# Layer 1 of a two-layer graph network: edges left in dst order, node rows spread by one-hot matmuls, sums added at src by accumulating scatters

### What is the reference?

```python
def layer0(x, a, e16, e4, src, dst):            # 192 weights of an edge
    w0, w1, w2, w3 = split(silu(e16 @ Wfc1) @ Wfc2)
    f0, f1 = x0 @ Wl1_0 * a, x1 @ Wl1_1 * a
    e0, e1 = f0[src], f1[src]
    msg = [w0*e0*sh0, w3*dot(e1, sh1), w1*e0*sh1, w2*e1*sh0]
    return sc + alpha * linear(segment_mean(msg, dst))
def layer1(x, e3, e64, src, dst):               # 224 weights of an edge
    rhat = e3 / norm(e3); sh1 = sqrt(3) * rhat
    w0, w1, w2, w3, w4 = split(relu(e64 @ W_fc1) @ W_fc2)
    xs, xv = (s @ W_nl0)[dst], (v @ W_nl1)[dst]
    tp = [w0*xs, w3*dot(xv, sh1), w1*xs*sh1, w2*xv, w4*cross(xv, sh1)]   # 480 numbers of an edge
    agg = segment_sum(tp, src) / 32
    return gated(linear(agg) + skip)
x = layernorm(x + layer0(...)); x = layernorm(x + layer1(...))
```

### Which lines change?

Layer 1 keeps the order of `dst`. The ranking by `src`, the moves and `ordered1` go; `edge_attr_64` is copied to `ordered64` by plain DMAs. In layer 1 the rows of a tile's nodes come from one block, so the block is loaded (`xblk`) and spread to the edges by a one-hot matmul (`hotT`, `px`). Messages of one tile with equal `src` are summed by a 128x128 equality matrix (`same`, `pp`), four extra columns tell which of them is the first, and the 128 sums of a tile are added to an HBM table by an indirect DMA with an add (`send`); the others go to a dump row. Each of the four tiles of a step has its own table, and a tile's scatter waits for the one before it in that table. At the end the four tables are read back and folded. In layer 0 a product (`tu`) goes from VectorE to ScalarE.

```diff
+        ordered64 = nc.dram_tensor("ordered64", (E + STEP, EF), F32).ap()
+        ids = nc.dram_tensor("ids", (E + STEP, 2), I16).ap()
+        sums = [nc.dram_tensor(f"sums{t}", (N + DUMP, MW), F32).ap() for t in range(T)]
...
-                def moves(m, v, n):
-                    if not before(m, SL):
-                        sp.wait_ge(s_row1[v], n * (16 * SC))
-                    sp.dma_start(in64[:, v, :, :].rearrange("p c w -> p (c w)"),
-                                 d64[:, bass.ds(m * (SC * 64), SC * 64)]).then_inc(s_load1[v], 16)
-                    sp.dma_start(inmeta[:, v, :, :].rearrange("p c w -> p (c w)"),
-                                 meta_d[:, bass.ds(m * (SC * META), SC * META)]).then_inc(s_load1[v], 16)
-                    sp.dma_start(inplace[:, v, :], place_d[:, bass.ds(m * SC, SC)]).then_inc(s_load1[v], 16)
...
+            def edge_loads(s, u, turn):
+                if is_step(s):
+                    if not before(s, DEEP):
+                        sp.wait_ge(ef_turned, s - (DEEP - 1))
+                    sp.sem_inc(passed[0], 1)
+                    for h in range(PARTS):
+                        first = sp.value_load(start_i[0:1, bass.ds(s * PARTS + h, 1)], min_val=0, max_val=E)
+                        sp.dma_start(ef[:, u % DEEP, h, :],
+                                     flat64[bass.ds(first * EF, n1)].rearrange("(p w) -> p w", p=128)).then_inc(ef_in[u % DEEP], 16)
...
+                    for h in range(PARTS):
+                        first = sp.value_load(start_i[0:1, bass.ds(s2 * PARTS + h, 1)], min_val=0, max_val=E)
+                        sp.dma_start(idb[:, d, h, :],
+                                     flat_ids[bass.ds(first * 2, PIECE * 2)].unsqueeze(0).to_broadcast([128, PIECE * 2])).then_inc(ids_in[d], 16)
+                        off = sp.value_load(accoff_i[0:1, bass.ds(s2 * PARTS + h, 1)], min_val=0, max_val=(NB - 1) * MW)
+                        sp.dma_start(xblk[:, d, h, :],
+                                     table1[bass.ds(off * (TSTRIDE // MW), TB)].rearrange("(p w) -> p w", p=BN)).then_inc(xblk_in[d], 16)
...
+            def fetch(g):
+                for t in range(T):
+                    if not before(g, 1):
+                        sp.wait_ge(folded, g * 3 - (2 if t == 0 else 1 if t == 2 else 0))
+                    sp.dma_start(got[:, t, :, :],
+                                 sums[t][0:N, :].rearrange("(b p) f -> p b f", p=BN)[:, bass.ds(g * GB, GB), :]).then_inc(got_in[t], 16)
...
-                def moves(m, v, n):
-                    pool.wait_ge(s_made1, m + 1)
-                    for c in range(SC):
-                        pool.indirect_dma_start(ordered[1][0:E, :],
-                                                bass.IndirectOffsetOnAxis(ap=inplace[:, v, c:c + 1], axis=0),
-                                                row1[:, v, c, :], None).then_inc(s_row1[v], 16)
...
+            def send(s, u, turn):
+                pool.wait_ge(placed, s + 1)
+                for t in range(T):
+                    if not before(s, 1):
+                        pool.wait_ge(landed[t], s * 16)
...
+                    pool.indirect_dma_start(sums[t], bass.IndirectOffsetOnAxis(ap=where[:, u % DEEP, t:t + 1], axis=0),
+                                            agg[:, u % DEEP, t, 0:MW], None, compute_op=ALU.add).then_inc(landed[t], 16)
...
+                    for t in range(T):
+                        last = mm(px[:, t, 0:F], hotT[:, u2 % 2, t, :], xblk[:, d, t % 2, :])
+                    last.then_inc(expanded, 1)
...
+                    mm(pp[:, t % 2, :], same[:, u4 % 2, t, :], msg1[:, u4 % DEEP, t, :]).then_inc(summed, 1)
...
+                    for t in range(T):
+                        sh0 = rows[:, u3, t * ROWW + SH4:t * ROWW + SH4 + 1]
+                        last = nc.scalar.activation(tu[:, b3, t, :], pw[:, b3, t, 0:96], ACT.Copy, scale=sh0)
+                    last.then_inc(weighed, 1)
...
+                def scale(t):
+                    if not is_step(s2):
+                        return
+                    if t == 0:
+                        act.wait_ge(xcopied, s2 + 1)
+                        if not before(s2, 2):
+                            act.wait_ge(mixed, s2 - 1)
+                    for m in range(3):
+                        last = nc.scalar.activation(gsh[:, u2 % 2, t, m * F:(m + 1) * F], xs[:, u2 % 2, t, :], ACT.Copy,
+                                                    scale=sh_r[:, bass.ds(s2 * (T * 3) + (t * 3 + m), 1)])
+                    if t == T - 1:
+                        last.then_inc(scaled, 1)
...
+                def take(t):
+                    if not is_step(s4):
+                        return
+                    act.wait_ge(summed, s4 * T + (t + 1))
+                    if not before(s4, DEEP):
+                        act.wait_ge(landed[t], s4 * 16 - (DEEP - 1) * 16)
+                    nc.scalar.copy(agg[:, u4 % DEEP, t, :], pp[:, t % 2, :]).then_inc(taken, 1)
+                if is_step(s2):
+                    act.wait_ge(expanded, s2 + 1)
+                    if not before(s2, 2):
+                        act.wait_ge(opened, s2 - 1)
+                    nc.scalar.copy(xs[:, u2 % 2, :, :], px[:, :, 0:F]).then_inc(xcopied, 1)
...
+                    dve.wait_ge(summed, s4 * T + T)
+                    if not before(s4, DEEP):
+                        dve.wait_ge(landed[T - 1], s4 * 16 - (DEEP - 1) * 16)
+                    cp(agg[:, d4, T - 1, :], pp[:, (T - 1) % 2, :]).then_inc(taken_last, 1)
...
+                    there = idb[:, d, :, :].rearrange("p h (e j w) -> p h j e w", j=2, w=2)[:, :, :, :, 0]
+                    here = src_f[:, bass.ds(s2 * T, T)].rearrange("p (j h) -> p h j", j=2).unsqueeze(3).to_broadcast([128, PARTS, 2, TILE])
+                    tt(same[:, b, :, :].rearrange("p (j h) e -> p h j e", j=2), there, here, ALU.is_equal).then_inc(matched, 1)
...
+                    there = idb[0:BN, d, :, :].rearrange("p h (e j w) -> p h j e w", j=2, w=2)[:, :, :, :, 1]
+                    node = blk125[0:BN, bass.ds(s * PARTS, PARTS)].unsqueeze(2).unsqueeze(3).to_broadcast([BN, PARTS, 2, TILE])
+                    tt(hotT[:, u % 2, :, :].rearrange("p (j h) e -> p h j e", j=2), there, node, ALU.is_equal).then_inc(spread, 1)
...
+                    tt(dup[:, :, :], agg[:, d4, :, MW:MC], thresh[:, :].unsqueeze(1).to_broadcast([128, T, CODES]),
+                       ALU.is_ge).then_inc(checked, 1)
...
+                    nc.vector.tensor_reduce(later[:, :], dup[:, :, :], AX.X, ALU.max).then_inc(checked, 1)
...
+                    stt(where[:, u4 % DEEP, :], later[:, :], lane[:, 0:1], src_f[:, bass.ds(s4 * T, T)],
+                        ALU.mult, ALU.max).then_inc(placed, 1)
...
+                for a, n in ((0, 1), (2, 2)):
+                    for t in (a, a + 1):
+                        dve.wait_ge(got_in[t], g * 16 + 16)
+                    tt(got[:, a + 1, :, :], got[:, a + 1, :, :], got[:, a, :, :], ALU.add).then_inc(folded, 1)
...
-                            tt(tu[:, :, :], Wt[:, :, 0:96], R[:, :, 16:17].to_broadcast([128, T, 96]), ALU.mult).then_inc(P, 1)
```

More of the change, by code:

```diff
@@ L24 @@
 STEP = T * TILE
[L27 to L31, removed]
+PARTS = 2
+PIECE = STEP // PARTS
+NSTEP = -(-(NB + (E - NB) // PIECE) // PARTS)
+NPIECE = NSTEP * PARTS
 UN = 8
 SL = 4
+UL = 6
+DEEP = 3
 CH = 40
 NCH = EC // CH
[L36 to L42, removed]
 MW = 480
+CODES = 4
+MC = MW + CODES
 CNT = 448
 PW = 256
+XW = 176
 SIDE = 192
@@ L48 @@
 EPS = 1e-5
+NONE = 2 * N
+TB = BN * F
+TSTRIDE = -(-TB // MW) * MW
+DUMP = 128
 assert NB * BN == N and EP * EC == E and NCH * CH == EC and NCH % 2 == 0
[L50 to L59, removed]
+assert NSTEP % SL == 0 and NPIECE <= 512 and NCH == 4 * NG and GB == NB // NG and NONE < 2 ** 15
+ROWW = 25
+EF = 64
+SH4, SH3, IDX, KEY = 16, 20, 23, 24
 KEEP = (F, SIDE)
-OPS = (9, 10)
+OPS = 8
 FIN = (13, 9)
@@ L147, in gnn_kernel, with cut @@
         hT = sb("hT", [128, 2, 2, 128])
-        msg = sb("msg", [128, 2, T, MW])
-        hot = sb("hot", [128, 2, T, BN])
         kl = sb("kl", [128, T])
-        tu = sb("tu", [128, T, 96])
-        tq = sb("tq", [128, T, S])
         ta = sb("ta", [128, T, 3 * V])
         td = sb("td", [128, T, V])
[L155 to L171, removed]
+        dup = sb("dup", [128, T, CODES])
+        later = sb("later", [128, T])
+        where = sb("where", [128, DEEP, T], I32)
+        one = sb("one", [128, 5400])
+        two = sb("two", [128, 4016])
+        def cut(whole, at_, rows_, *shape):
             n = 1
@@ new lines, in gnn_kernel @@
+        gath = cut(one, 0, 128, SL, T * F)
+        hot = cut(one, 2560, 128, 2, T, BN)
+        tu = cut(one, 3560, 128, 2, T, 96)
+        tq = cut(one, 4328, 128, T, S)
+        rows = cut(one, 4584, 128, UN, T * ROWW)
+        msg = cut(two, 0, 128, 2, T, MC)
+        same = cut(one, 0, 128, 2, T, TILE)
+        hotT = cut(one, 1024, BN, 2, T, TILE)
```

(177 more changed lines are left out.)

901 lines of the change are left out of this document (438 added, 463 removed).

### Where does the old version spend its time?

How to read it: one execution, slowest core, us unless ns; L and a number is a source line. 1 busy time by engine, 2 the same in 40 slices (tenths; PEclk the granted TensorE clock), 3 DMA queues, 4 the chain that set the end, 5 groups by cost and what they waited for, 6 DMA issues and landing times.

```text
span 3871.9 us, 57665 instructions
## 1 busy us (share of the span) xinstructions
PE 2675.6 (69%) x9702; PEld 1480.7 (38%) x9702; DVE 2540.4 (66%) x5675; ACT 1429.4 (37%) x4836; POOL 2754.2 (71%) x2495
## 2 busy tenths in 40 slices
PE   2326555665655556666666667667999999999986
PEld 1223223332323223333333334554444444444446
DVE  7924444444444444566666665216999999999984
ACT  4321111111111111011111111226888888888874
POOL 0317777777777777777777777776777777777760
PEclk9997877777777877788888787557999999999995
DMA  2332222222222222222222224223333333333350
GB/s 76 112 101 59 58 57 60 56 60 56 59 58 57 59 56 61 60 62 61 60 63 60 60 62 51 55 56 79 87 88 89 88 88 88 88 88 88 88 65 21
DMA packets 351967, 265.07 MB, mean 68 GB/s; under 512 B 183431, under 2 KB 313559, under 8 KB 351683
## 3 DMA queue, kind: packets, MB, share of 16 engines
q0 software_dynamic: 118272, 165.35, 19.5%
q1 hardware_dynamic: 226716, 91.94, 10.2%
q10 hardware_dynamic: 6820, 6.40, 0.5%
HBM read 216.79 MB, written 45.79 MB: 68 GB/s over the span
## 4 chain that ended last, share of the span: by engine, by line
POOL 44%; issue 21%; DVE 15%; DMA 5%; DVEq 5%; PE 4%; SPq 3%; ACT 1%; POOLq 1%; ACTq 0%
POOL ordered L520 23%; POOL gath L512 21%; DVE acc L1081 4%; DVEq L1075 3%; DVE msg L1163 3%; DMA msg<-in_edge_attr 2%; PE pa L540 2%; PE pw L540 2%; DVE ta L1158 1%; DVE msg L1161 1%; DMA gath<-table,rows 1%; SPq L412 1%; DVE hot L1155 1%; DVE td L1153 1%; DVE msg L1160 1%
## 5 line engine op out<-in xcount | busy, mean ns | idle before, releaser
L540 PE MATMUL pa<-msg,hot 128*125 128x449 f32 (+1 forms) x3328 | 1745.1, 678 | 867.8 <-DVE msg L1142 800.6
L512 POOL DMA_INDIRECT gath<-table,rows x1664 | 1672.3, 1005 | 588.7 <-issue 488.8
L540 PEld LDWEIGHTS pa<-msg,hot 128*125 128x125 f32 x3328 | 728.0, 230 | 1684.9 <-DVE acc L1081 832.6
L520 POOL DMA_INDIRECT ordered<-gsh x800 | 1034.4, 1293 | 249.8 <-issue 241.1
L794 ACT ACTIVATE gsh<-gath,rows 128x160 f32<-128x160 f32 x2496 | 818.7, 414 | 136.7 <-DVE kl L1121 66.4
L1129 DVE TENSOR_TENSOR tu<-pw,rows 128x384 f32<-128x384 f32 x208 | 116.0, 558 | 895.2 <-DMA gath<-table,rows 882.4
L1081 DVE TENSOR_TENSOR acc<-acc,pa 125x449 f32 (+1 forms) x832 | 534.3, 642 | 18.3 <-PE pa L540 18.2
L746 ACT COPY gsh<-gsh 125x256 f32<-125x256 f32 x200 | 80.8, 404 | 1098.9 <-DMA gsh<-place 1096.4
L540 PE MATMUL pw<-fc,hT 64*128 64x192 f32 (+1 forms) x3328 | 431.2, 358 | 0.0
L540 PEld LDWEIGHTS pw<-fc,hT 64*128 64x128 f32 x3328 | 296.5, 187 | 70.8 <-DVE msg L1163 63.9
L774 ACT COPY efT<-pz 64x128 f32<-64x128 f32 x208 | 53.4, 257 | 694.7 <-PE pz L608 694.6
(11 more groups left out here) (183 smaller groups left out, 2638.3 us busy)
## 6 DMA issues: line engine op xcount, KB each, us to landing
rows<-ordered SPq DMA_DIRECT2D x416, 70.0 KB, 1.9
gath<-table,rows POOLq DMA_INDIRECT x1664
gsh<-in_edge_attr SPq DMA_DIRECT2D x200, 125.0 KB
ordered<-gsh POOLq DMA_INDIRECT x800, 3.0
rows<-ordered SPq DMA_DIRECT2D x416, 22.0 KB
ordered<-msg SPq DMA_DIRECT2D x80, 107.4 KB
msg<-in_edge_attr SPq DMA_DIRECT2D x20, 312.5 KB
gsh<-meta SPq DMA_DIRECT2D x200, 11.7 KB
```

Of the source, the lines that this page charges most:

```text
L512: pool.indirect_dma_start(gath[:, u % SL, t * F:(t + 1) * F], None, table[k], bass.IndirectOffsetOnAxis(ap=i_ap, axis=0)).then_inc(gathere ...
L520: pool.indirect_dma_start(ordered[1][0:E, :], bass.IndirectOffsetOnAxis(ap=inplace[:, v, c:c + 1], axis=0), row1[:, v, c, :], None).then_i ...
L540: return nc.tensor.matmul(o, l, r, start=start, stop=stop)
```

### How fast was the old version?

| what | value |
|---|---|
| median of 3 runs | 3874.01 us |
| the profiled execution: span | 3871.9 us |
| PE, DVE, ACT, POOL busy | 2675.6, 2540.4, 1429.4, 2754.2 us |
| POOL share of the chain that ended last | 44% (L520 23%, L512 21%) |
| DMA: moved, mean rate | 265.07 MB, 68 GB/s |

### What did the forecast say?

VectorE should bound layer 0's loop; layer 1's step was estimated at 8.6 us. The terms, 3874 - 1145 (layer 0 and neighbours) + 680 (layer 1) + 130 (reading tables), gave about 3540 us, range 3200 to 3950.

### What happened to the run time?

Change in run time: +5.3%.

The kernel after takes 4079.43 us (median of 4 runs, 4069.99 to 4090.32) against 3874.94 us: a ratio of 1.0531, with an interval from 1.0507 to 1.0556. The profiled execution's span is 4068.3 us.

| stage | before, us | after, us | difference | the prediction's |
|---|---|---|---|---|
| setup, to layer 0's first sum | 300 | 549 | +249 | -40 |
| layer 0's loop | 2099 | 1183 | -916 | -915 |
| between the layers | 260 | 178 | -82 | -190 |
| layer 1's loop | 1124 | 1855 | +731 | +680 |
| end | 89 | 303 | +214 | +130 |

What follows compares the result with a forecast made beforehand.

Steps and rivals of the forecast that it cites:

- some 40 us of setup: Before layer 0's loop: some 40 us of setup saved, counted in the 1145 us given back by layer 0 and its neighbours.
- the wait for the gathers: Layer 0's loop: VectorE's wait before its first product, 882 us on gathers, goes; 880 us taken off.
- 80 us that stay: Layer 0's loop: waits expected to remain, 80 us subtracted from the saving.
- one product less on VectorE: Layer 0's loop: the product tu leaves VectorE, 115 us taken off.
- 4 us a step for GpSimd and 5.7 for VectorE: Layer 0's loop without the moves: each engine's need per step, VectorE's without tu, so VectorE should bound.
- 8.6 us a step: Layer 1's loop: estimated new step against 5.35 us before, 680 us more.
- the scatters' bytes: Layer 1's loop: four scatters together carry 983 KB a step, which no profile row prices.
- ScalarE's chain with TensorE: Layer 1's loop: ScalarE keeps twelve scalings and gains four copies, about 7.3 us a step, chained with TensorE.
- the drained moves: Between the layers: late moves drained there disappear, 190 of the 300 us taken off.
- reading four tables: End of the kernel: reading four tables (24 MB) back adds about 130 us.
- The way to slower that was named: Layer 1's accumulating scatter: 3 us each tile makes a 12 us step, kernel about 4250 us; slower overall 0.17.

### Why was the prediction wrong?

The kernel got slower by 5.3% because what the new scheme adds costs more than the moves and the reordering did. Layer 0's loop gave back 916 us (2099 to 1183), once GpSimd's queue no longer carried the 800 scatters, and the stage between the layers 82 us. Against that stand 731 us in layer 1's loop, 249 us in the setup and 214 us at the end. What turned a gain into a loss is the setup: with the copy of edge_attr_64 and the clearing of the tables spread over layer 0's loop, and nothing else changed, the kernel took 3835 us, 1% less than before (ratio 0.9896, interval 0.9876 to 0.9915). That is still 295 us above the forecast.

**The setup: the step that failed.** The forecast put it as "with some 40 us of setup" saved, for the ranking by src that goes, and no term held the 24 MB of clearing and the 25.6 MB of copying that ScalarE now issues ahead of its first work in the loop. The four clearing DMAs held ScalarE's queue 118 us and three times 48 us, its first instruction of the loop came at 534 us, and layer 0's first sum at 549 us instead of 300. With that traffic moved into the loop the first sum came at 288 us, so even without it the setup gave back 12 us and not 40. The setup is 289 of the 531 us by which the forecast of the span was off; the rest is 108 us between the layers, 84 us at the end and 51 us in layer 1's loop.

**Layer 0's loop: the right size, in part by luck.** The forecast took 915 us off: the wait for the gathers, less 80 us that stay, and one product less on VectorE; the traces show 916. It reckoned 4 us a step for GpSimd and 5.7 for VectorE, so that VectorE would bound. The step is 5.7 us, but the engines are exchanged: VectorE is busy 1029 of 1183 us, 4.95 us a step, and still waits 149 us for gathers, while GpSimd issues gather behind gather, 1123 ns each in this loop and 0.3 us between two, 5.7 us a step. The forecast left out these 0.3 us, which the page before has as 488.8 us of "issue" before the 1664 gathers.

**Layer 1's loop: nearly the right size, without the mechanism.** The forecast said 8.6 us a step; it is 8.76. It named the scatters' bytes, without a price, and ScalarE's chain with TensorE, at 7.3 us, and did not say how 8.6 comes of them. Two bounds of nearly the same length hold the step. One is that chain: ScalarE copies the spread rows, works through nine scalings and takes two sums before TensorE can go on, 8.66 us for a round in the trace. The other is in no term of the forecast: SyncE's queue, which loads six offsets and issues six DMAs a step and waited 0.7 us of the 1000 from 2400 to 3400 us. With the add taken out of the scatters the queue got slack and the step stayed at 8.72 us; with the chain shortened and the add kept the step stayed at 8.66 us, held by the queue; with both it fell to 8.07 us and the kernel to 3911 us, and SyncE's queue, which never waits there, holds it again. Even then the loop is 1702 us against 1124.

**Between the layers: mis-sized.** The forecast gave 190 of 300 us to the drained moves. The stage fell from 260 to 178 us with no move left in it; TensorE is busy 154 us of those 178, at a granted clock of 0.51, the lower level of 1.2 GHz, as before (0.52).

**The end: mis-sized.** 130 us were forecast for reading four tables, 214 us measured. VectorE waits 219.1 us for the tables. The reads run at about 124 GB/s with the DMA engines a third busy, which makes some 194 us for 24 MB; the rest are pauses, in which SyncE's queue waits for a group's result, to store it, before it issues the next reads (152.3 us of waiting, in part while reads run; it waits 16 us for the folds that free the buffer).

**The way to slower that was named** was a step of 12 us, held by issue and landing of the scatters. It did not come: without the add an issue fell from 1554 to 974 ns at the median and the step did not change.

### What carries over to other kernels?

When a change moves an accumulator from on-chip memory to HBM, price the whole life of the tables: who clears them, on whose queue and ahead of what, and who reads them back at what rate. A DMA issued on a compute engine's queue can keep that engine from its work: here one clearing DMA did so for 48 to 118 us. When taking away a full resource changes nothing, look for a second bound of the same length, and take both away in one run before calling either innocent. Look for it also in the queue of an engine that computes nothing: here SyncE's held the step, and no table of busy times has it.

### What was not expected of the hardware?

- The scatter with the add cost GpSimd 1554 ns at the median for 128 rows, with rows of 1920 B and of 128 B alike; without the add it cost 974 ns (rows of 1920 B).
- A row of 1920 B took 207 ns of one DMA engine with the add and 83 ns without (0.304 x 16000 us over 460 x 128 rows); a row of 128 B with the add still took 62 ns (0.228 x 16000 us over 459 x 128).
- The page's GB/s counts the rows once: 175 GB/s with the add and 176 without it, at shares of 1.01 and 0.57.
- Clearing a table (5859 KB) held the issuing queue 48 to 118 us, though the issue of 19 DMAs that copy edge_attr_64, 1.25 MB each, took 12.5 us.
- A register load on SyncE took 503 ns at the median and up to 1199 ns in layer 1's loop of the kernel after; the same kind of load took 268 ns, and never more than 282, in the kernel before.
